# A three-block decoder layer: last stage by channel halves, residual in PSUM, scalar_tensor_tensor for normalisation and masks, zero products, new order

**Profiler page.** One profiled execution on the slowest core, in us unless ns is written; L12 is line 12 of the kernel. 1 busy time (PEld: TensorE's weight loads), 2 busy tenths in 40 slices (PEclk: granted clock), 3 DMA queues, 4 the chain that ended last, 5 costly groups with the idle time before them and its releaser, 6 DMA issues.

```text
span 86.3 us, 1766 instructions; the slowest of 8 cores (81.5 to 86.3 us)
## 1 busy us (share of the span) xinstructions
PE 71.3 (83%) x607; PEld 54.0 (62%) x609; DVE 52.5 (61%) x187; ACT 39.6 (46%) x96; POOL 26.7 (31%) x48
## 2 busy tenths in 40 slices
PE   4808995799999999899969999999979965789600
PEld 2108974456879686467858798878958843646200
DVE  5800115999999225654699979885740447549660
ACT  0320115400842490189534599786888724142200
POOL 7999970220730041814792300000000020100220
PEclk9999999858999999999999999999999999999996
DMA  1879999950000004655366600000000000000011
GB/s 6 189 155 297 300 294 291 312 247 4 0 8 0 0 0 104 150 135 131 86 147 154 135 0 0 8 0 0 0 8 0 0 8 4 0 0 0 0 47 47
DMA packets 5233, 7.05 MB, mean 82 GB/s; under 512 B 792, under 2 KB 4128, under 8 KB 5096
## 3 DMA queue, kind: packets, MB, share of 16 engines
q1 hardware_dynamic: 4408, 6.60, 28.3%
q10 hardware_dynamic: 816, 0.34, 2.2%
HBM read 4.51 MB, written 0.20 MB: 55 GB/s over the span
## 4 chain that ended last, share of the span: by engine, by line
PE 57%; issue 11%; DVE 9%; ACT 8%; DMA 7%; POOL 4%; POOLq 1%; ACTq 0%; DVEq 0%
PE ps L813 7%; DMA w<-in_wpack 7%; PE ps L610 7%; PE ps L779 7%; PE ps L828 6%; PE ps L660 4%; PE ps L677 4%; DVE xn L1046 4%; PE ps L632 3%; PE ps L852 2%; PE ps L747 2%; POOL rstd L318 2%; PE ps L793 2%; PE ps L706 2%; PE ps L762 2%
## 5 line engine op out<-in xcount | busy, mean ns | idle before, releaser
L1122 DVE TENSOR_REDUCE m<-ps 100x1 fp32r<-100x361 f32 x32 | 15.2, 527 | 3.2 <-PE ps L779 3.0
L318 POOL TENSOR_TENSOR rstd<-var,mhalf 100x1 f32<-100x1 f32 x6 | 3.3, 553 | 36.9 <-DVE var L1042 36.9
L462 ACT ACTIVATE pe<-ps 121x400 f32<-121x400 f32 x24 | 11.1, 502 | 2.7 <-PE ps L813 2.4
L813 PE MATMUL ps<-qstack,kstack 128*121 128x256 f32 x48 | 9.9, 299 | 0.5 <-ACT pe L462 0.5
L779 PE MATMUL ps<-kstack,qstack 96*100 96x362 f32 x32 | 9.9, 365 | 0.0
L813 PEld LDWEIGHTS ps<-qstack,kstack 128*121 128x121 f32 x48 | 7.6, 183 | 1.4 <-ACT pe L462 0.8
L610 PE MATMUL ps<-xT_sb,w 128*128 128x200 f32 x16 | 5.7, 551 | 3.0 <-DMA w<-in_wpack 3.0
L610 PEld LDWEIGHTS ps<-xT_sb,w 128*128 128x128 f32 x16 | 5.2, 334 | 3.9 <-DMA w<-in_wpack 3.9
L660 PE MATMUL ps<-ctx,w 128*128 128x361 f32 x16 | 7.1, 563 | 0.0
L1046 DVE TENSOR_SCALAR xn<-y,mv,rstd 100x256 f32<-100x256 f32 x6 | 4.4, 734 | 4.0 <-POOL rstd L318 4.0
L307 POOL TENSOR_TENSOR kl<-kt,kh 128x361 fp32r<-128x361 f32 x4 | 3.8, 961 | 6.8 <-ACT kh L399 6.8
(11 more groups left out here) (124 smaller groups left out, 142.4 us busy)
## 6 DMA issues: line engine op xcount, KB each, us to landing
kstack<-kh SPq DMA_DIRECT2D x16, 90.2 KB, 2.1
w<-in_wpack SPq DMA_DIRECT2D x5, 256.0 KB, 7.6
w<-in_wpack SPq DMA_DIRECT2D x1, 1280.0 KB, 11.1
ctx<-in_ctxT SPq DMA_DIRECT2D x2, 361.0 KB, 8.2
kstack<-kl SPq DMA_DIRECT2D x8, 90.2 KB, 2.2
w<-in_wpack ACTq DMA_DIRECT2D x1, 256.0 KB, 5.7
xT_sb<-in_xT SPq DMA_DIRECT2D x1, 200.0 KB, 2.9
x_sb<-in_x SPq DMA_DIRECT2D x1, 200.0 KB
```

The lines of the kernel that those rows point to most:

```text
L318: pool.tensor_tensor(rstd[k][b][:], var[k][b][:], mhalf[:], ALU.pow).then_inc(ln[k][b], 1)
L462: act.activation(pe2[:, (UNITS * b + u) % SLOTS], scores[:, :, 0:2 * S], ACT.Exp, scale=SCALE2).then_inc(exp_ok[b], 1)
L813: last = pe.matmul(ps[0:KEYS, EXPS[u % 2], i * QW:(i + 1) * QW], kstack[b][:, 2 * g + i, kc * KEYS:(kc + 1) * KEYS], qstack[b][:, 2 * g + ...
L1122: dve.tensor_reduce(m2[b][:, h:h + 1], ps[0:S, MAX[(H2 * b + h) % len(MAX)], 0:SC], AX.X, ALU.max).then_inc(max_ok[b], 1)
```

**Timings so far.**

| What | Value |
|---|---|
| device time, 3 runs | 88.5 us median (87.51 to 88.75) |
| device time of the profiled execution | 88.13 us |
| its span, core 0, the slowest (fastest core: 81.5 us) | 86.3 us |
| busy: PE, PEld, VectorE, ScalarE, GpSimd | 71.3, 54.0, 52.5, 39.6, 26.7 us |
| chain that ended last, by engine | PE 57%, issue 11%, VectorE 9%, ScalarE 8%, DMA 7%, GpSimd 4% |
| PE busy in 50-60, 60-70, 70-80, 80-86.3 us | 10.00, 9.04, 7.97, 1.24 us |
| VectorE busy in 50-60, 60-70, 70-80, 80-86.3 us | 8.06, 3.89, 6.66, 2.61 us |
| granted clock of TensorE, core 0, 15-16, 17-18, 18-19, 20-21 us | 1.00, 0.50, 0.50, 1.00 |
| granted clock in 16-20 us on cores 1, 4 and 7 | 1.00 |
| spans of cores 0 to 7 | 86.3, 81.5, 84.6, 83.6, 85.8, 83.9, 83.1, 84.5 us |

**Task.**

```python
# x: (16, 100, 256), ctx_1024: (16, 361, 256), fp32; H1 = 8 heads of 32, H2 = 16 heads of 16
def attn1(x):                                   # self-attention, 10 largest scores of a row
    scores = einsum("bhqd,bhkd->bhqk", Q, K) * 32 ** -0.5
    thr = top_k(scores, 10)[0][..., 9:10]
    attn = softmax(where(scores >= thr, scores, -inf)) @ V
    distilled = (attn.reshape(-1, 64) @ Wd.T + bd).reshape(B, S, D)
    gate = sigmoid(x.mean(axis=1) @ Wg.T + bg) @ Wgp.T + bgp
    return (gate * distilled + (1 - gate) * attn) @ Wo.T + bo
def attn2(x, ctx):                              # cross-attention
    return softmax((x @ Wq + bq) @ k(ctx).T * 16 ** -0.5) @ v(ctx) @ Wout + bout
def ffn(x):
    x_prev = concat([0, x[:, :-1]], axis=1)
    xr, xk = (mu * x + (1 - mu) * x_prev for mu in (mu_r, mu_k))
    return sigmoid(xr @ W_r.T) * (square(relu(xk @ W_k.T)) @ W_v.T)
x = layernorm(x + attn1(x)); x = layernorm(x + attn2(x, ctx_1024)); x = layernorm(x + ffn(x))
```

**Patch.**

- Last stage, sequence 1: the attention output is read out, transposed, divided, transposed back, biased and multiplied by the output weights in two halves of 128 channels, in separate PSUM banks. The residual is put into the output bank by an identity product (`open_y2`), and statistics and normalisation read PSUM (`stats_y2`, `norm_y2`). The token shift is made of a scaled copy by ScalarE (`own_share`) and one VectorE operation from PSUM (`add_before`) for each half; relu, square and the last two products also go by halves. Sequence 0 keeps its old steps, with read-out and division split.
- The normalisations and the masks use scalar_tensor_tensor with a broadcast operand in place of tensor_scalar.
- Products with a zero operand: ten instead of six at the start; 2 x 4 of 100 columns into the open banks between the transposed scores and the mask product (`keep_open`), one later (`keep_exped`); those of `keep_early` and `keep_maxed` are no longer called.
- All engines' instruction orders are new; three tiles are no longer kept for each sequence.

```diff
-WARM = 6
+WARM = 10
...
-        OUT2 = 6
-        MISC = (7, 3)
-        RK = (7, 0)
-        FF = (7, 1)
+        OUT2 = ((6, 6), (6, 2))
+        MISC = 7
+        O2 = ((7, 7), (5, 3))
+        Y2 = (7, 0)
+        KF = ((7, 7), (6, 7))
+        RK = (2, 0)
+        FF = (4, 1)
...
+            def evac_oT(b, c):
+                act.wait_ge(pv2_ps[b], UNITS if b == 0 else UNITS // C * (c + 1))
+                act.activation(oT[b][:, 2 * c:2 * c + 2].rearrange("p g q -> p (g q)"),
+                               ps[:, OUT2[b][c], 2 * c * S:2 * (c + 1) * S], ACT.Copy).then_inc(oT_ok[b], 1)
+
+            def evac_aT2(b, c):
+                act.wait_ge(aT2_ps[b], C if b == 0 else c + 1)
+                col = c * S if b == 0 else D
+                act.activation(aT2[b][:, c], ps[:, O2[b][c], col:col + S], ACT.Identity, bias=v(f"bv2_{c}")
                                ).then_inc(aT2_ok[b], 1)
 
-            def relu_k(b):
-                act.wait_ge(mix_ps[b], 1)
-                act.activation(kr[b][:].rearrange("p c q -> p (c q)"), ps[:, MISC[b], D:D + C * S], ACT.Relu
-                               ).then_inc(kr_ok[b], 1)
-
-            def square(b):
-                act.wait_ge(kr_ok[b], 1)
-                act.activation(ka[b][:], kr[b][:], ACT.Square).then_inc(kr_ok[b], 1)
...
+            def own_share(dst, mu, n, c):
+
+                act.wait_ge(aT2_ps[1], C + c + 1)
+                if n > 1:
+                    act.wait_ge(shift_ok[1], c + 1)
+                act.activation(dst[1][:, c], ps[:, O2[1][c], 0:S], ACT.Copy, scale=v(f"{mu}_{c}")).then_inc(share_ok, 1)
...
+            def relu_part(c):
+                act.wait_ge(mix_ps[1], c + 1)
+                act.activation(kr2[:, c], ps[:, KF[1][c], 0:S], ACT.Relu).then_inc(kr_ok[1], 1)
...
+            def keep_open():
+
+                for j in range(HC1):
+                    pe.matmul(ps[0:S, TURN + j, 0:S], warm[:, 0:S], warm[:, 0:S], start=False, stop=False)
+
+            def keep_exped():
+                pe.wait_ge(pT_ok, NB * C)
+                pe.matmul(ps[:, TURN + 3, :], warm[:, 0:P], warm[:], start=True, stop=True)
...
+                if b > 0 and u == UNITS // 2:
+                    pe.wait_ge(max_ok[b], H2 - 2)
                 for j in range(H4):
-                    last = pe.matmul(ps[VW2 * j:VW2 * (j + 1), OUT2, g * S:(g + 1) * S], vx[b][:, kc, H4 * g + j],
+                    last = pe.matmul(ps[VW2 * j:VW2 * (j + 1), OUT2[b][g // 2], g * S:(g + 1) * S], vx[b][:, kc, H4 * g + j],
                                      pe2[:, (UNITS * b + u) % SLOTS, j // 2, (j % 2) * S:(j % 2 + 1) * S], start=(kc == 0),
                                      stop=(kc == NK - 1))
                 last.then_inc(pv2_ps[b], 1)
...
+            def open_y2():
+
+                pe.wait_ge(xres_ok[1], 1)
+                pe.wait_ge(max_ok[1], H2 - 1)
+                pe.matmul(ps[0:S, Y2[1], 0:D], ident[0:S, 0:S], xres[1][:], start=True, stop=False)
+
+            def out2(b, c):
+                pe.wait_ge(aT2_ok[b], C if b == 0 else c + 1)
+                col = D if b == 0 else 0
+                mm = pe.matmul(ps[0:S, Y2[b], col:col + D], aT2[b][:, c], W["o2"][:, c], start=(b == 0 and c == 0),
+                               stop=(c == C - 1))
+                if c == C - 1:
+                    mm.then_inc(y2_ps[b], 1)
+
+            def turn_x2(c):
+                pe.wait_ge(ln[1][1], 6)
+                pe.transpose(ps[:, O2[1][c], 0:S], xn[1][1][:, c * P:(c + 1) * P], ident[0:S, 0:S]).then_inc(aT2_ps[1], 1)
...
+            def mix_k_part(i):
+                pe.wait_ge(shift_ok[1], i + 1)
+                if i == 0:
+                    pe.wait_ge(kr_ok[0], 1)
+                    pe.wait_ge(oT_ok[1], 1)
+                for c in range(C):
+                    last = pe.matmul(ps[:, KF[1][c], 0:S], W["k"][:, i, c * P:(c + 1) * P], xk[1][:, i],
+                                     start=(i == 0), stop=(i == C - 1))
+                    if i == C - 1:
+                        last.then_inc(mix_ps[1], 1)
...
+            def mix_out_part(i):
+                pe.wait_ge(shift_ok[1], 2 * C + i + 1)
+                mm = pe.matmul(ps[0:S, FF[1], 0:D], ka[1][:, i], W["v"][:, i], start=(i == 0), stop=(i == C - 1))
+                if i == C - 1:
+                    mm.then_inc(mix_ps[1], 1)
...
             scores_turned(0, 0)
+            keep_open()
+            keep_open()
             gate_hidden()
             project_k2(0, 0, 0)
             project_k2(0, 0, 1)
+            drop_keys(0, 0)
             project_v1(0)
+            scores_turned(0, 1)
+            gate_out()
...
-            turn_out(1)
-            keep_maxed()
-            turn_norm(0, 1, MISC[0], 0, aT2_ps)
-            keep_maxed()
-            turn_a2(1)
-            out2(1)
-            mix_k(0)
+            turn_out(1, 0)
+            turn_out(1, 1)
+            turn_norm(0, 1, MISC, 0, aT2_ps)
+            turn_a2(1, 0)
+            turn_a2(1, 1)
+            open_y2()
+            out2(1, 0)
+            out2(1, 1)
+            mix_k()
             mix_r(0)
-            turn_norm(1, 1, MISC[1], 0, aT2_ps)
-            mix_out(0)
-            mix_k(1)
+            turn_x2(0)
+            turn_x2(1)
+            mix_out()
+            mix_k_part(0)
+            mix_k_part(1)
             mix_r(1)
-            mix_out(1)
+            mix_out_part(0)
+            mix_out_part(1)
...
+            def stats_y2():
+                dve.wait_ge(y2_ps[1], 1)
+                dve.bn_stats(st[1][1][:], ps[0:S, Y2[1], 0:D]).then_inc(ln[1][1], 2)
...
                 dve.wait_ge(ln[k][b], 5)
-                dve.tensor_scalar(xn[k][b][:], y[k][b][:], mv[k][b][:, 0:1], rstd[k][b][:], ALU.subtract, ALU.mult
-                                  ).then_inc(ln[k][b], 1)
+                dve.scalar_tensor_tensor(xn[k][b][:], y[k][b][:], mv[k][b][:, 0:1], rstd[k][b][:].broadcast_to([S, D]),
+                                         ALU.subtract, ALU.mult).then_inc(ln[k][b], 1)
+
+            def norm_y2():
+                dve.wait_ge(ln[1][1], 5)
+                dve.tensor_scalar(xn[1][1][:], ps[0:S, Y2[1], 0:D], mv[1][1][:, 0:1], rstd[1][1][:], ALU.subtract, ALU.mult
+                                  ).then_inc(ln[1][1], 1)
...
-                    dve.tensor_scalar(drop[b][:, h], s1[b][:, h], top2[b][:, h, TOPK - 9:TOPK - 8],
-                                      lift[b][:, h:h + 1], ALU.is_lt, ALU.add).then_inc(drop_ok[b], 1)
+                    dve.scalar_tensor_tensor(drop[b][:, h], s1[b][:, h], top2[b][:, h, TOPK - 9:TOPK - 8],
+                                             lift[b][:, h:h + 1].broadcast_to([S, S]), ALU.is_lt, ALU.add
+                                             ).then_inc(drop_ok[b], 1)
...
-            def residual2(b):
-                dve.wait_ge(y2_ps[b], 1)
-                dve.wait_ge(xres_ok[b], 1)
-                dve.tensor_tensor(y[1][b][:], ps[0:S, MISC[b], D:2 * D], xres[b][:], ALU.add).then_inc(ln[1][b], 1)
-
...
+            def inverse2(b, c):
+                dve.wait_ge(o_ps[b], C if b == 0 else c + 1)
+                col = c * D if b == 0 else 0
+                o = ps[0:S, O2[b][c], col:col + D].rearrange("p (h e) -> p h e", e=VW2)
+                dve.reciprocal(rden2[b][:, H2 // C * c:H2 // C * (c + 1)], o[:, :, DH2]).then_inc(a2_ok[b], 1)
+
+            def attended2(b, c):
+                dve.wait_ge(a2_ok[b], 2 * c + 1)
+                col = c * D if b == 0 else 0
+                o = ps[0:S, O2[b][c], col:col + D].rearrange("p (h e) -> p h e", e=VW2)
+                r = rden2[b][:, H2 // C * c:H2 // C * (c + 1)].rearrange("p (h a) -> p h a", a=1)
+                dve.tensor_tensor(a2[b][:, c * P:(c + 1) * P].rearrange("p (h d) -> p h d", d=DH2), o[:, :, 0:DH2],
+                                  r.broadcast_to([S, H2 // C, DH2]), ALU.mult).then_inc(a2_ok[b], 1)
...
+            def add_before(dst, k, n, c):
+                dve.wait_ge(share_ok, n + c)
+                dve.scalar_tensor_tensor(dst[1][:, c, 1:S], ps[:, O2[1][c], 0:S - 1], before[:, k + c:k + c + 1],
+                                         dst[1][:, c, 1:S], ALU.mult, ALU.add).then_inc(shift_ok[1], 1)
+
+            def square_part(c):
+                dve.wait_ge(kr_ok[1], c + 1)
+                dve.tensor_tensor(ka[1][:, c], kr2[:, c], kr2[:, c], ALU.mult).then_inc(shift_ok[1], 1)
...
+            round_ident()
             evac_k1(0)
             evac_k1(1)
             top8(0, 0)
             lifted_max(0, 0)
-            top8(0, 1)
-            lifted_max(0, 1)
             without_top8(0, 0)
-            top8(1, 0)
             next8(0, 0)
             dropped(0, 0)
+            top8(1, 0)
+            without_top8(1, 0)
+            top8(0, 1)
+            next8(1, 0)
+            lifted_max(0, 1)
             without_top8(0, 1)
             next8(0, 1)
             dropped(0, 1)
             top8(1, 1)
-            without_top8(1, 0)
```

(136 more changed lines are left out.)

221 lines of the change are left out of this document (110 added, 111 removed).

**Estimate beforehand.** Bounds named: TensorE busy from about 50 to 70 us, sequence 1's exposed last-stage chain, and a middle normalisation holding up TensorE's queue. Terms 2.0 + 0.9 + 0.4 + 0.3 = 3.6 us, from 88.5 to 84.9 us; range 82.6 to 87.4 us.

**Effect.** New time over old: 0.9616, so faster.

The changed kernel takes 85.49 us (median of 4 runs, 84.54 to 86.09) against 88.3 us before (median of 4 runs, 87.51 to 88.75); the ratio is 0.9616 with a 95% interval of 0.9548 to 0.9685. It is faster, by about 3 us. Ratios leave out executions in which one core or die was disturbed; where too few were left, only the median and the extremes are given.

What follows compares the result with a forecast made beforehand.

Steps and rivals of the forecast that it cites:

- 0.4 for the clock: Early: four key products take 2.53 us at half clock, 1.44 at full; zero products may keep the clock, counted 0.4 us.
- 0.3 for the order: Early: the new order, with the first masks used sooner, may bring 0.3 us net of the added products.
- other cores kept the clock without the zero products: Early: the reason given for counting only 0.4 us for the clock.
- Middle, forecast 0.9 us: Sequence 1's normalisation, 1.94 us beside GpSimd, 0.41 us without: 1.5 us leave, part hidden by queued products, so 0.9 us.
- scalar_tensor_tensor would not stretch beside GpSimd: Middle: the condition under which 1.5 us leave sequence 1's normalisation step, of which 0.9 us were counted.
- Last stage, forecast 2.0 us: Sequence 1's exposed chain of small steps: residual addition, token shift and work by halves together save about 2.0 us.
- three terms of 0.3 us: Last stage, by halves: about 0.3 us each for the bias steps, for read-out, and for transpose and division together.
- forecast 0.43: Last stage: the residual addition leaves sequence 1's chain, 0.43 us.
- forecast 0.37 and a part of 0.3: Last stage: the token shift's difference leaves the chain, 0.37 us; shift and relu with square by halves, 0.3 us.
- nothing gets shorter there: From about 50 to 70 us TensorE is nearly always busy, so no gain was expected.
- a clock that falls in the last stage without its two zero products: Last stage: clock falls to half, four groups cost about 4.4 us, kernel 89.3 us; over 2% slower had chance 0.09.

Runs made afterwards that it cites:

- a second kernel with the same early part: The kernel before with ten zero products at the start in place of six and the new last stage, nothing else: 86.49 us, ratio 0.98 (0.9691 to 0.9909).

**Why the prediction was right in the total and wrong in its parts.**

The kernel went from 88.3 to 85.49 us, ratio 0.9616 (0.9548 to 0.9685); forecast were 84.9 us, from 88.5 us (the median of the first three runs), and a range of 82.6 to 87.4 us. The main cause is TensorE's clock in the early part, from the weights' landing to the first normalisation. This part took 26.32 us before and 24.30 us after in the mean over the cores, 2.02 us of the 2.90 us that the five stretches between common events lost together. With six zero products at the start put back in place of ten, and nothing else, it took 25.66 us and the kernel 86.88 us. The new order gave about 0.7 to 0.8 us of the 2.02 us. The last stage gave 0.97 us and the second attention 0.58 us; the stretch between the two normalisations of block 1 took 0.44 us more (0.27 us on the cores that kept the clock there), and the tail 0.23 us more.

**Early part, forecast 0.7 us (0.4 for the clock, 0.3 for the order), measured 2.0 us.** The step that failed was that other cores kept the clock without the zero products. They kept it from 16 to 20 us, which was the window the forecast went by; but seven of eight had run their first sixteen projections in 4.4 to 5.7 us, where the same products take 2.97 us at the full clock. With ten zero products at the start in place of six, alone, the projections went from 4.77 to 3.60 us in the mean and the kernel took 87.67 us, ratio 0.9866 (0.9791 to 0.9941). In the changed kernel, six in place of ten gave a ratio to before of 0.981 (0.9733 to 0.9887). The first records of the full clock show why: with ten products they stand before 8 us on 35 of 40 cores in five profiled executions, with six on 5 of 24 in three. The Trainium skill, "TensorE: Matmul & The Clock Gate", section "What's actually happening", says that the default state is throttled and that activity releases the throttle. By that rule, the trace agrees.

The ten do not always reach. On eight of the 40 cores, all with weights that landed after 7.2 us, TensorE had been idle from its last zero product to the landing; the clock had come up and fell again at 7.4 to 8.8 us, and the projections took 4.4 to 4.7 us. With the ten alone, the clock also fell on five cores between 11 and 16 us (on three in a second kernel with the same early part), and half of what the projections had gained was lost. The eight small zero products between scores and masks may make that rarer: without them the changed kernel took 87.19 us, 85.61 to 89.22, and the time in this part without a record of the full clock went from 1.9 to 5.1 us a core; executions scatter too much to call this shown. The order's own share is read from cores that had the full clock throughout: 24.4 to 24.5 us on five cores of four kernels with the old order, 23.1 to 24.1 us in the changed kernel (23.1 to 24.5 us with tensor_scalar or six zero products put back), so about 0.7 to 0.8 us with the 0.57 us of the added products already in it, where 0.3 was forecast. No run took the new order alone, and the one later zero product was not tried alone.

**Middle, forecast 0.9 us, measured a loss of 0.44 us.** The failed step is that scalar_tensor_tensor would not stretch beside GpSimd. It does: 2.06 us beside two key subtractions and 0.94 us beside a residual addition, against 0.47 us alone. With tensor_scalar put back in the changed kernel the same instructions took 1.93, 0.81 and 0.41 us, and the stretch 9.17 us, as long as before. So the new form costs 0.06 to 0.13 us each, 0.27 us here and 0.28 us in the last stage, and the new order only moved the long wait from sequence 1 to sequence 0; the other 0.17 us of the 0.44 us are one core whose clock fell at 33 us. The Trainium skill says in "SBUF — State Buffer", section "Who interferes with whom", that a VectorE instruction with two SBUF inputs contends with a GpSimd instruction that reads SBUF. The inverse deviation, spread over the row, is such a second input. By that rule, the trace agrees. That tensor_scalar is held up almost as long is measured; its cause stays open. The masks cost the same in both forms (326 ns in the mean before, 322 ns after, each on the slowest core).

**Last stage, forecast 2.0 us, measured 0.97 us.** The mechanism was right and the sum mis-sized. The new last stage alone took 12.95 us instead of 14.59, so 1.64 us, and the kernel with it 87.04 us, ratio 0.9791 (0.9706 to 0.9877). There, read-out, division with transposes, and bias by halves saved 0.49 us up to the end of the output product, where three terms of 0.3 us stood. The residual addition saved 0.46 us (forecast 0.43) and the new token shift 0.86 us (forecast 0.37 and a part of 0.3). Relu and square by halves saved at most 0.08 us; in the trace TensorE is at the gate product when the squares are ready. The forecast left out that normalising from PSUM takes 0.55 us instead of 0.41. The changed kernel gave 0.67 us of the 1.64 us back: about 0.4 us because sequence 0's second normalisation now stands beside a residual addition of GpSimd (0.81 us with tensor_scalar, 0.41 us where the addition stands elsewhere), and 0.28 us by the form with two inputs. With that the output product ends 4.32 us after the last value product, against 4.28 us before: the gain of the halves is used up. The forecast also left out 0.23 us more in the tail, where the two stores are now issued closer together; that this is the cause was not tried alone.

**Second attention, not forecast, 0.58 us less.** It was said that nothing gets shorter there. From the end of sequence 1's first normalisation to the last value product it went from 25.53 to 24.95 us on all cores. It is the order: with the new last stage and its banks in the old order the stretch took 25.60 us, and with tensor_scalar or six zero products in the new order 24.96 us. Sequence 0's division now stands ahead of the last three row maxima; these end later (20.40 us into the stretch instead of 18.97), but only 4.55 us of work is left behind them instead of 6.56. Which of the moves in the order brings this was not tried.

**The other way out that was named, a clock that falls in the last stage without its two zero products, did not come.** In all eight profiles, on every core, the clock stayed full from the second attention to TensorE's last product; six of the eight kernels had no zero product in the last stage, and the new last stage alone took 12.95 us so.

So the total was near for the wrong reasons: 1.3 us too little early and 0.6 us in the second attention stood against 1.0 us too much in the last stage, 1.3 us in the middle and 0.2 us in the tail. That they nearly cancelled is luck.

**What to carry to other kernels.**

Judge the start of a kernel by the durations of its first products on every core, not by one core's clock in one window: here seven of eight cores lost time there, and the slowest core of eight sets the time. Zero products pay when they bring the clock up during a wait for data; but they must last until the data land, as eight of 40 cores lost the clock again shortly before or after that. Whether some more are worth their time where TensorE has only small products afterwards was not settled here. An instruction with a broadcast SBUF operand is no way round GpSimd; what helps is to keep GpSimd's next instruction away from the short VectorE step on the chain, and each reorder must be read again for who now stands beside whom.

**What the runs showed of the hardware.**

The view of the granted clock says 1.00 where the trace has no record yet. On core 6 of the kernel before, the first record of the clock stands at 9.48 us; in 5 to 7 us, while the projections ran at little more than half the rate of the full clock, the view reads:

```profile
5.00:7.00 2.00, 2.00 (x6) 2.00 (x7) 0.00 (x0) 0.26 (x1) 2.00 (x1) 1.00 0.87 197
```

Six products of 200 columns are counted in 2 us there; in the changed kernel's core 0 twelve from 7 to 9 us:

```profile
7.00:9.00 2.00, 2.00 (x12) 2.00 (x13) 0.21 (x2) 0.52 (x2) 2.00 (x2) 1.00 0.97 273
```

A normalisation of 100x256 by tensor_scalar took 0.41 us from SBUF and 0.55 us from PSUM, and the one from PSUM was never stretched, though GpSimd was idle beside it in each run.
